# The sixth slice of a 704-wide down projection: 64 rows in place of 128 padded ones

## The diff under test

The down weights are no longer padded. Each expert's load becomes three DMAs (5 slices of 128 rows with 64 rows of a sixth, and the up weights as before), the semaphores count to 48, and the sixth slice multiplies over 64 partitions in the shared and the routed experts. The zeroing of the upper half of the sixth slice of HT goes, and the shared expert's Silu of the sixth slice covers 64 partitions.

```diff
@@ load1
         q.dma_start(up, gu.rearrange("(k p) n -> p k n", p=128)).then_inc(sem(f"w_{e}"), 16)
-        q.dma_start(dn, d.rearrange("(k p) n -> p k n", p=128)).then_inc(sem(f"w_{e}"), 16)
+        q.dma_start(dn[:, 0:5, :], d[0:640, :].rearrange("(k p) n -> p k n", p=128)).then_inc(sem(f"w_{e}"), 16)
+        q.dma_start(dn[0:64, 5, :], d[640:704, :]).then_inc(sem(f"w_{e}"), 16)
@@ shared_down
-        o = 4 * F1 + j * D
+        r, o = ROWS1[j], 4 * F1 + j * D
...
-            m = pe.matmul(half(4 + t // 2, t), HS[:, n % 2, t * 128:(t + 1) * 128], W[:, o:o + D],
+            m = pe.matmul(half(4 + t // 2, t), HS[0:r, n % 2, t * 128:(t + 1) * 128], W[0:r, o:o + D],
@@ shared_pe
-        pe.wait_ge(*at(1, "w_0", 32))
+        pe.wait_ge(*at(1, "w_0", 48))
@@ shared_act
-            act.activation(HS[:, n % 2, :], PS[:, bank, :], ACT.Silu).then_inc(sem("silu"), 1)
+            act.activation(HS[0:r, n % 2, :], PS[0:r, bank, :], ACT.Silu).then_inc(sem("silu"), 1)
@@ pe_down1
         for j in range(NJ1):
-            o = 4 * F1 + j * D
-            m = pe.matmul(PS[:, 6, 0:D], HT[:, r % 2, j, :], W[:, bass.ds(slot * SLOT + o, D)],
+            n, o = ROWS1[j], 4 * F1 + j * D
+            m = pe.matmul(PS[:, 6, 0:D], HT[0:n, r % 2, j, :], W[0:n, bass.ds(slot * SLOT + o, D)],
@@ pe_way
-                    pe.wait_ge(*at(1, f"w_{r + 1}", 32))
+                    pe.wait_ge(*at(1, f"w_{r + 1}", 48))
@@ dve_way
-            settle(v, dve.memset(HT[64:128, :, 5, :], 0.0))
@@ laid_out
-    a["sdT"] = np.pad(i["L1_ffn_sd"].T, ((0, NJ1 * 128 - F1), (0, 0)))
+    a["sdT"] = c(i["L1_ffn_sd"].T)
-    a["rdT"] = np.pad(i["L1_ffn_rd"].transpose(0, 2, 1), ((0, 0), (0, NJ1 * 128 - F1), (0, 0)))
+    a["rdT"] = c(i["L1_ffn_rd"].transpose(0, 2, 1))
```

## The computation

```python
H, I, E_ROUTED, TOP_K = (256, 704, 7, 2)
def _expert(h, g, u, d):
    return jnp.einsum('...i,hi->...h', jax.nn.silu(h @ g.T) * (h @ u.T), d)
shared_out = _expert(x, sg, su, sd)
...
scores, idx = jax.lax.top_k(probs, TOP_K)
scores = scores / scores.sum(axis=-1, keepdims=True)
w = jnp.sum(scores[..., None] * jax.nn.one_hot(idx, E_ROUTED, dtype=x.dtype), axis=-2)
out = shared_out
for e in range(E_ROUTED):
    out = out + w[..., e:e + 1] * _expert(x, rg[e], ru[e], rd[e])
```

## The kernel as it stood

| | before |
|---|---|
| time, median of 3 | 590.04 us |
| time of the profiled execution | 590.8 us |
| its span | 589.6 us |
| PE busy | 541.6 us (92%) |
| PEld busy | 362.9 us (62%) |
| DVE busy | 259.6 us (44%) |
| ACT busy | 208.6 us (35%) |
| share of PE in the chain that ended last | 81% |
| mean granted TensorE clock | 0.953 |

### One profiled run, no edit

The page is one execution under the profiler, slowest core; times in us unless marked ns, Lnnn a source line. Parts: engine busy times, 40 slices in busy tenths (PEclk is TensorE's granted clock), DMA queues, the critical chain, the costliest instruction groups (busy, mean ns, idle before and its releaser), DMA issues.

```text
span 589.6 us, 8023 instructions
## 1 busy us (share of the span) xinstructions
PE 541.6 (92%) x2865; PEld 362.9 (62%) x2867; DVE 259.6 (44%) x767; ACT 208.6 (35%) x393; POOL 84.6 (14%) x124
## 2 busy tenths in 40 slices
PE   2998999989989998898699998999999999999995
PEld 1455455654878887665345443665667777777774
DVE  5476687552427263473645643333222212222120
ACT  2444545343346652235444363231112222122221
POOL 2300500023002200200000000006302222112222
PEclk9999999999989999559879898999999999999999
DMA  8400007993013220492000004302492222122212
GB/s 299 153 1 0 2 1 258 367 341 133 4 36 105 87 65 33 160 393 90 2 0 1 2 0 173 130 1 81 140 343 38 28 36 35 30 36 28 37 16 26
DMA packets 39167, 54.70 MB, mean 93 GB/s; under 512 B 3213, under 2 KB 32845, under 8 KB 39120
## 3 DMA queue, kind: packets, MB, share of 16 engines
q1 hardware_dynamic: 29840, 40.46, 20.5%
q0 software_dynamic: 4336, 6.75, 6.0%
q10 hardware_dynamic: 4944, 6.89, 3.5%
HBM read 39.58 MB, written 14.51 MB: 92 GB/s over the span
## 4 chain that ended last, share of the span: by engine, by line
PE 81%; DVE 6%; ACT 5%; DMA 3%; POOL 3%; issue 3%; SPq 0%; POOLq 0%; DVEq 0%; ACTq 0%
PE PS L1669 15%; PE PS L713 10%; PE PS L724 8%; PE PS L1694 8%; PE PS L741 6%; PE PS L1470 4%; PE PS L1481 4%; PE PS L300 4%; PE PS L320 4%; PE PS L1593 3%; POOL scratch_rows L1433 2%; PE PS L1682 2%; PE PS L1604 2%; PE PS L731 2%; PE PS L289 2%
## 5 line engine op out<-in xcount | busy, mean ns | idle before, releaser
L877 DVE TENSOR_REDUCE W<-PS 128x2 f32<-128x512 f32 x128 | 84.9, 687 | 67.7 <-PE PS L713 67.0
L713 PE MATMUL PS<-W 32*128 32x256 f32 x512 | 98.7, 440 | 6.8 <-ACT W L575 5.3
L724 PE MATMUL PS<-W 32*128 32x512 f32 x256 | 94.6, 669 | 2.0 <-ACT W L969 1.3
L1669 PE MATMUL PS<-W,PR 128*128 x304 | 96.1, 460 | 0.3 <-issue 0.3
L713 PEld LDWEIGHTS PS<-W 32*128 32x128 f32 x512 | 64.8, 206 | 40.1 <-issue 19.7
L1669 PEld LDWEIGHTS PS<-W,PR 128*128 128x128 f32 x304 | 56.3, 191 | 25.8 <-issue 0.7
L1694 PE MATMUL PS<-W,PR 128*128 x228 | 52.4, 380 | 0.7 <-DVE PR L1715 0.7
L2398 POOL DMA_INDIRECT out<-PR,slots x19 | 29.5, 1555 | 137.8 <-ACT PR L2342 110.5
L1694 PEld LDWEIGHTS PS<-W,PR 128*128 128x128 f32 x228 | 43.4, 190 | 9.6 <-issue 1.0
L969 ACT ACTIVATE PR<-PS 128x512 f32<-128x512 f32 x64 | 35.0, 599 | 20.8 <-PE PS L724 20.7
L969 ACT ACTIVATE W<-PS 128x512 f32<-128x512 f32 x64 | 34.9, 598 | 19.7 <-PE PS L724 19.7
(11 more groups left out here) (263 smaller groups left out, 688.2 us busy)
## 6 DMA issues: line engine op xcount, KB each, us to landing
W<-in_L_ffn_W SPq DMA_DIRECT2D x16, 512.0 KB, 9.6
W<-in_rguT SPq DMA_DIRECT2D x5, 1408.0 KB, 10.9
W<-in_rdT SPq DMA_DIRECT2D x5, 768.0 KB, 12.6
W<-in_mask SPq DMA_DIRECT2D x3, 1024.0 KB, 13.7
scratch_rows<-W SPq DMA_DIRECT2D x1, 2860.0 KB, 15.2
W<-in_rguT ACTq DMA_DIRECT2D x2, 1408.0 KB, 11.8
VR<-scratch_rows SPq DMA_DIRECT2D x19, 130.0 KB, 2.1
scratch_x<-W SPq DMA_DIRECT2D x1, 2048.0 KB, 14.2
```

The source lines that it names most:

```text
L713: m = pe.matmul(PS[:, u % 3, q * FK:(q + 1) * FK], QT[r:r + 32, g, c:c + 128], KT[r:r + 32, g, b * FK:(b + 1) * FK], start=True, stop=True)
L724: pe.matmul(PS[:, 3 + u % 3, :], KT[r:r + 32, g, b * FK + kb * 128:b * FK + (kb + 1) * 128], QT[r:r + 32, g, 512 * b:512 * (b + 1)], start ...
L877: dve.tensor_reduce(NM[:, s % 2, q:q + 2, c], PS[:, u % 3, :].rearrange("p (q n) -> p q n", q=2), AX, ALU.max).then_inc(sem("m_free"), 1)
L1669: m = pe.matmul(PS[:, b0 + hf, 0:352], XS[:, r % 2, k, :], W[:, bass.ds(slot * SLOT + o, 352)], start=(k == 0), stop=(k == 1))
```

## On the chip

Change in run time: +1.3%.

The changed kernel took 597.09 us (median of 4 runs, 594.78 to 603.63) beside 590.42 us for the kernel before. The ratio is 1.0127, with a 95% interval of 1.0085 to 1.0168: about 7 us slower. Forecast were 594.7 us and, as the likeliest class, a change within 1%.

What follows compares the result with a forecast made beforehand. TensorE was taken as the bound in the routed experts. Routed pairs, 4.8 us less 0.15, and about 0.1 us for the shared expert gave +4.7 us: 590.0 + 4.7 = 594.7 us, range 589.5 to 597.5.

Steps and rivals of the forecast that it cites:

- Fewer partitions save nothing: Routed down projection on TensorE: time follows the columns, 0.216 us per 256, so fewer partitions make no instruction shorter.
- A passage costs: Every down projection: changing from 128 to 64 partitions and back costs TensorE time, as partition changes already in the trace do.
- the case in which going to 64 partitions switches nothing: Strongest way to the other side: nothing switches in the array, the 21 pairs cost nothing, time stays at 589.8 us.
- A pair costs about 0.25 us: Partition change on TensorE: 0.10 us on the way in and 0.15 us on the way back, read from old-trace neighbours.
- 19 pairs, less 0.15 us: Routed experts: 19 pairs, 4.8 us, less 0.15 because nothing follows the last one.
- Within 1%: Whole kernel: a change within 1% had chance 0.63, slower by over 1% 0.33, faster by over 1% 0.04.
- The shared expert, about 0.1 us: Shared expert: two pairs, the first beside the wait for scattered rows, the second's way back in a gap; about 0.1 us.
- The extra DMA issues on ScalarE, within the slack, up to 1 us at risk: Just before ScalarE's first routed Silu: extra issues estimated to stay within that tile's slack, up to 1 us at risk.

## Looking back

### Why the prediction was right in its mechanism and too small in its size

**The main cause.** The change made the kernel 1.27% slower (0.85% to 1.68%), about 7 us, because the routed down projection now goes from 128 to 64 partitions and back once in each of 19 tiles, and a pair of such passages costs TensorE 0.39 us. With the 64 partitions put into the old kernel's routed down projection and nothing else, the time was 597.08 us beside 589.24 us, the whole loss. With the whole change except these routed 64 partitions, the time from one routed tile to the next went back from 8.59 us to 8.20 us, its value in the old kernel. With the 64-partition product split into two halves, that time was 8.60 us when the halves stood side by side and 8.99 us when they stood apart: the same instructions, but two pairs of passages.

**Fewer partitions save nothing: right.** The prediction said that a matmul's time follows its columns. With 96 partitions in the sixth slice a tile still took 8.20 us, and with 64 or 32 it took 8.59 and 8.58 us.

**A passage costs: right in kind.** The prediction took the mechanism from neighbours in the old trace, where products over 3 and 32 partitions stand between products over 128. It also named the case in which going to 64 partitions switches nothing, with 589.8 us (0.2 us under its base, without a reason given). That did not happen. The Trainium skill, TensorEngine Tiling (Array Packing), Key Properties, says that changing the tiling mode drains TensorE. The same page of the Trainium skill, Available Configurations, lists configurations of 128, 64 and 32 rows. The runs agree with both: 64 and 32 partitions cost 0.39 us a pair, 96 nothing, and eight 64-partition instructions in a row cost no more than two. No trace shows the mode itself, so that it is this drain which costs the 0.39 us is argued and not shown.

**"A pair costs about 0.25 us": this step failed.** It measured 0.38 to 0.39 us. The error lies in how the pair was read. In the changed kernel the loss of a pair shows in three places: 0.09 us ahead of the first matmul of the new kind, 0.19 us between that one and the first of the old kind, and 0.10 us behind that. The prediction added 0.10 us from ahead of the way in and 0.15 us from behind the way back, and missed the middle.

It took these from a 32-partition float32 product and a 3-partition bf16 product of the old trace. At the 32-partition product the middle could not be read, since its matmuls overlap one another: eight took 1.07 us, where eight of 256 columns over 128 partitions take 1.73. And the 0.15 us behind it seem to hold a second passage. The four transposes there took 0.59 us from start to start, but they come before products that use 32 columns of the array. The same number of transposes after a 32-partition product took 352.25 - 351.75 = 0.50 us in the old trace where other transposes followed:

```profile
351.75 0.66 PE L749 MATMUL PS<-ident,W 128*128 128x128 f32 x4
352.25 1.03 PE L289 MATMUL PS<-ident,CT 128*128 128x128 f32 x8
```

At the 3-partition product the whole pair could be read. It comes to about 0.26 us with transposes behind it. With 256-column matmuls behind it, as in the changed kernel, it comes to 0.29 us:

```profile
231.71 0.28 PE L1483 MATMUL PS<-W,onesb 3*128 3x256 bf16 x1
231.92 1.99 PE L1481 MATMUL PS<-W,PR 128*128 128x256 f32 x8
233.84 0.28 PE L1483 MATMUL PS<-W,onesb 3*128 3x256 bf16 x1
```

From start to start these take 233.84 - 231.71 = 2.13 us. The eight alone would take 1.73 and the bf16 instruction 0.11, an estimate from eight bf16 matmuls of 512 columns that took 1.72 us. The eight lose 0.19 us, as the matmuls on the two sides of the 64-partition product do. The middle loses 0.10 us, where float32 loses 0.19. So a single bf16 instruction was used as the price of a float32 one, and the difference lies in the middle. With 32 float32 partitions the pair measured 0.39 us as with 64. Whether the rest is the type or the 3 rows was not tried. The Trainium skill, TensorE: Matmul & The Clock Gate, Weight-path perf modes — Fast Weight Load (FWL) and DoubleRow, says that the fast weight load is on for 128 weights of a type other than float32. No run here isolates it, though the bf16 load took 0.09 us beside 0.18 us for the first float32 load after a passage.

**"19 pairs, less 0.15 us": one pair too many.** With 0.39 us the prediction's sum would be 19 x 0.39 - 0.19 = 7.2 us. But the chain that ended last leaves TensorE after the eighteenth down product, in both kernels. The last output waits for the transfer of the eighteenth tile's output to land (at 597.06 us in the changed kernel), and the nineteenth product is done before that (at 595.77 us). So 17 whole pairs and one way in count: 17 x 0.39 + 0.20 = 6.8 us. The traces have it: from the first routed matmul to the end of the eighteenth down product pass 591.21 - 431.82 = 159.4 us, against 579.11 - 426.52 = 152.6 us before.

**"Within 1%" as the likeliest class: wrong, by the price of the pair.** The forecast 4.7 us are 0.8% and the 6.8 us of the traces are 1.2%, and the line of 1% lies between them. The range went from 589.5 to 597.5 us. The median of 597.09 us lies just inside it, but the measured ratio of 1.0127, applied to the 590.04 us from which the forecast started, gives 597.53 us, just beyond it.

**The shared expert, about 0.1 us: not contradicted, not confirmed.** Each of its two passages into 64 partitions shows 0.19 us for its eight matmuls. But the stretch from its sixth up projection to the first routed matmul took 431.82 - 394.96 = 36.9 us, against 37.1 us before. The prediction placed the first pair beside the wait for scattered rows. The wait that shrank is another one: TensorE waits for VectorE's addition to X soon after that pair, 0.97 us before and 0.56 us after. The second pair comes just ahead of the routed tiles, where the old kernel had a gap of 0.26 us and the changed one has none.

**The extra DMA issues on ScalarE, within the slack, up to 1 us at risk: small, but not always within the slack.** In the changed kernel the first routed Silu starts 3.2 us after the first routed matmul, against 2.7 us before, and TensorE waited for nothing there. With the routed sixth slice back at 128 partitions and the rest of the change kept, it started 4.05 us after, and 16 up matmuls in a row took 0.18 us longer. In the kernels with the two halves they took 0.17 us longer (side by side) and 0.30 us longer (apart). The kernel with the routed sixth slice back at 128 partitions measured a ratio of 1.0040 (1.0011 to 1.0070) to the old one, of which some 2 us are not explained. So a small further loss from the split loads or the shared expert remains open.

### What to carry to other kernels

When a contraction leaves a remainder of 64 rows between neighbours of 128, and columns set the time on TensorE, padding the remainder can be cheaper than cutting it. Here the padding costs 64 KB of weights for each expert and a memset, all off the path, and the cut costs 0.39 us for each pair of passages in float32. If products over few partitions are needed, put them side by side, so that one pair serves for all. To price a passage from a trace, take the whole period of a group with and without it, start to start, with the same data type and the same kind of neighbours. The time just before or just behind the odd instruction shows only a part, and can hold a part of the next passage. And count the passages on the chain that ended last: here one of 19 was off it.

### What the runs showed of the hardware

- From 128 partitions to 64 and back costs 0.39 us in float32, and so does 32 in place of 64 (one run). 96 partitions cost nothing (8.20 us a tile).
- The surplus does not depend on how many instructions run in the narrow form: 0.19 us for two as well as for eight, start to start, at a granted clock of 1.00 in the routed stage of both kernels.
- Going to 64 columns of the stationary operand in a transpose shows no such cost. The sixth transpose is 128\*64 after five of 128\*128, and the six take 0.66 us, 0.11 us each. Products with 32 columns seem to have one: four transposes ahead of them took 0.59 us from start to start, and 0.50 us ahead of other transposes. No experiment isolates it.
